# Graph layer with an LSTM-like cell: self edges folded into the own rows' scale, the other edges listed anew, two gathers per tile

## The chip, the cores and the metric

The program runs on one core of one Trainium2 chip. The metric is the device time of one execution in microseconds (us); the smaller the better. The engines are named as in the profile: PE is TensorE, DVE is VectorE, ACT is ScalarE, POOL is GpSimd, SP is SyncE, which issues the plain transfers.

## What is computed

10,000 nodes with 512 features each and a list of 20,000 edges (`src`, `dst`), sorted by `dst`. Of the 20,000, 10,000 are self edges (`src == dst`), which the inputs add for every node; the graph layer then adds one more loop for each node by itself. Counted from the inputs. Cut to what matters:

```
def _L0_gnn_ref(x, W, b, gamma, beta, edge_index):
    loops = jnp.arange(N)
    src = jnp.concatenate([edge_index[0], loops])
    dst = jnp.concatenate([edge_index[1], loops])
    deg = segment_sum(ones, dst)
    dinv = rsqrt(deg)
    norm = dinv[src] * dinv[dst]
    for l in range(3):
        h = x @ W[l].T
        agg = segment_sum(h[src] * norm[:, None], dst) + b[l]
        mean, var = jnp.mean(agg, axis=0), jnp.mean((agg - mean) ** 2, axis=0)
        x = relu(gamma[l] * (agg - mean) * rsqrt(var + 1e-5) + beta[l])
    return x

x = x + _L0_gnn_ref(_layernorm(x), W, b, gamma, beta, stack([src, dst]))
x = x + _L0_ffn_ref(_layernorm(x)[None], ...)[0]     # a recurrent cell with four gates over the 10,000 rows
```

So a self edge of node n adds `h[n] * dinv[n]**2` to row n of `agg`, as the added loop does.

## The kernel before, in words

Nodes lie in 79 tiles of 128 rows (`USED`), edges in 157 edge tiles of 128 edges each (`LAST_EDGE_TILE` is 156). Three parts follow one another.

**The tables** (`graph_tables`). SP loads the edge list. DVE makes one-hot matrices of the destinations, eight edge tiles at a time in 20 halves (L158, L161), and PE sums their products into the degrees (L213). DVE and POOL then work out for every node tile `first_edge_tile`, the first edge tile that has edges of it, and `more_edge_tiles`, how many more it has than the window of three (L166 to L186, with one reduction over partitions on POOL, L111). The square root of the degrees is on ACT (L199), the reciprocal on DVE.

**The graph layers** (`graph_layers`). Stage `inputs` takes the 79 tiles once: SP loads the rows (L337), DVE measures and normalises them (L436, L444), PE turns them (L766) and multiplies them with the first layer's weights in three products of split precision (L778), ACT scales the result by `dinv` and stages it (L656), SP stores it in `table` in device memory (L341). ACT (in `inputs`) or DVE (later) keeps the same rows scaled a second time in `rows` (`own`): that is the added loop's term. SP's stream has the load of tile n+4 and the store of tile n one behind the other, each with a wait. Then for each of three layers stage `edges` goes over the 79 tiles:

- POOL (`fetch`) reads `first_edge_tile`, waits for a free slot, copies the three source numbers of every partition to `sources` (L391), waits for the copy and issues three indirect gathers of 128 rows of 2 KB from `table` (L394). Gathers and choices have two slots (`q`). If `more_edge_tiles` is above 0 a loop gathers the rest one by one (L406).
- DVE (`build`) reads both numbers, and makes the 0/1 matrices `choose` of 128 x 128 for the three edge tiles (L473, L476), two tiles ahead of `total`.
- PE (`sum_edges`) multiplies `choose` with `gathered` into `sum_ps`, one fp32 matmul per edge tile, each two entries in the trace (L791, rest L801).
- DVE (`total`, L495) scales the sum, adds `rows` and writes `summed`; PE turns it (L811), one tile behind; ACT copies it into `rows` (L698); DVE measures mean and variance of a quad of tiles (`measure_quad`, L504).

Between layers, `coefficients` and `products` do the normalisation and the next layer's product in much the same way as `inputs`.

**The recurrent part** (`gates_and_cell`), from about 2,117 us to the end, is not touched by the change.

The semaphore `sum_done` counts finished sums; `fetch`, `build` and `total` of a slot wait for it:

```
pool.wait_ge(sum_done, done + 1)
nc.gpsimd.tensor_copy(sources[:, q, :], t.src_i[:, bass.ds(first, WINDOW)]).then_inc(source_ready, 1)
hold(pool, source_ready, done + 1, passed)
for s in range(WINDOW):
    nc.gpsimd.indirect_dma_start(out=gathered[:, q, s, :], in_=table[:, :],
        in_offset=bass.IndirectOffsetOnAxis(ap=sources[:, q, s:s + 1], axis=0)).then_inc(fetched[q][s], 16)
```

## Time and profile before

| what | value |
|---|---|
| median of 3 runs | 4616.21 us (4610.74 to 4618.01) |
| the profiled execution's own time | 4609.66 us |
| its span, first to last instruction | 4607.7 us |
| mean granted TensorE clock | 0.98 |
| PE / DVE / ACT / POOL busy | 4142.8 / 2616.7 / 1716.6 / 976.2 us |
| tables, until SP's first load of weights | 0 to 53.9 us |
| stage `inputs` | 53.9 to 391.8 us |
| stage `edges`, first to last `total`, of the three layers | 412.4 to 778.8, 1039.6 to 1405.0, 1653.8 to 2018.3 us |

A busy share is an average over parts with different limits; what one stage is worth is read from the waits in that stage. In a timeline, a row gives start, duration, engine, line, operation, what is written from what, and in brackets how long the engine idled before and what released it ("issue": nothing that the profile shows, the instruction stream itself among it).

### The profile page before, as it was taken

The page shows a single profiled execution, that of the slowest core. Times are in us where ns is not written, and L with a number is a line of the kernel's source. Part 1 is how long each engine was busy: PE and PEld are TensorE (multiplying, and loading weights), DVE is VectorE, ACT ScalarE, POOL GpSimd, SP SyncE. Part 2 cuts the span into 40 slices and gives each one's busy share as a digit, 9 for nine tenths or more (in the row PEclk, how much of TensorE's full clock was granted, in tenths as well). Part 3 has the DMA queues.
Part 4 walks back from the last instruction along what each step waited for, and adds up shares of the span by engine and source line. Part 5 has one row for each costly group of instructions (what it writes and reads, how often), then busy time and mean ns, then how long its engine had stood idle before and what let it go on. Part 6 is the DMA issues. An engine that isn't in the chain of part 4 may idle for free.

```text
span 4607.7 us, 71615 instructions
## 1 busy us (share of the span) xinstructions
PE 4142.8 (90%) x17067; PEld 2934.8 (64%) x17068; DVE 2616.7 (57%) x6334; ACT 1716.6 (37%) x3820; POOL 976.2 (21%) x1168
## 2 busy tenths in 40 slices
PE   4887887988888988865999999999999999999997
PEld 3664333862336833334888888888888788888886
DVE  6553444544445544456878776555555466666665
ACT  2552111641114621145555554333333244444443
POOL 0003664006661046632000000000000011111110
PEclk9999999999999999997999999999999999999999
DMA  1444664225662245656233232222222144444442
GB/s 59 132 132 137 169 170 132 93 96 169 171 169 93 93 146 168 171 182 223 111 115 124 111 116 107 79 79 79 79 79 79 62 136 137 137 138 139 137 138 92
DMA packets 208340, 574.09 MB, mean 125 GB/s; under 512 B 29860, under 2 KB 38400, under 8 KB 188080
## 3 DMA queue, kind: packets, MB, share of 16 engines
q1 hardware_dynamic: 149104, 379.67, 23.4%
q0 software_dynamic: 59200, 194.03, 14.9%
q8 instruction: 11, 0.18, 0.0%
q14 instruction: 25, 0.20, 0.0%
HBM read 366.72 MB, written 206.86 MB: 124 GB/s over the span
## 4 chain that ended last, share of the span: by engine, by line
PE 52%; DVE 1%; issue 0%; POOL 0%; DMA 0%; ACT 0%; SPq 0%; POOLq 0%; DVEq 0%; ACTq 0%
PE cell_ps L1582 22%; PE gate_ps L1561 19%; PE cell_ps L1589 9%; PE x_turn_ps L1550 1%; PE turn_all_ps L1573 1%; PE gate_ps L1568 0%; DMA zin<-w_c_in 0%; PE x_turn_ps L1568 0%; PE turn_all_ps L1568 0%; POOL before L1027 0%; PE cell_ps L1661 0%; DVE state_weights_low L1276 0%; DMA ce_gnn<-table 0%; ACT state_weights_high L1448 0%; POOL gates L1027 0%
## 5 line engine op out<-in xcount | busy, mean ns | idle before, releaser
L791 PE MATMUL sum_ps<-gathered,choose 128*128 128x512 f32 x1422 | 802.9, 649 | 202.1 <-DMA gathered<-table,sources 186.4
L1582 PE MATMUL cell_ps<-state_weights_high,h_high 128*128 128x512 f32 x2528 | 913.3, 402 | 9.6 <-DVE state_weights_low L1276 7.8
L394 POOL DMA_INDIRECT gathered<-table,sources x711 | 686.3, 965 | 349.1 <-POOL sources L391 192.1
L1582 PE MATMUL cell_ps<-state_weights_low,h_high 128*128 128x512 f32 x1856 | 726.9, 392 | 0.0
L1589 PE MATMUL cell_ps<-state_weights_high,h_low 128*128 128x512 f32 x1856 | 661.0, 391 | 0.0
L791 PEld LDWEIGHTS sum_ps<-gathered,choose 128*128 128x128 f32 x1422 | 216.6, 190 | 647.2 <-DMA gathered<-table,sources 627.4
L1468 ACT ACTIVATE gates<-before 128x384 f32<-128x384 f32 x632 | 332.5, 526 | 755.1 <-DVE before L1310 743.1
L1582 PEld LDWEIGHTS cell_ps<-state_weights_high,h_high 128*128 128x128 f32 x2528 | 476.1, 188 | 125.6 <-issue 8.4
L1561 PE MATMUL gate_ps<-x_weights_high,ce_x_high 128*128 128x512 f32 x1264 | 514.9, 407 | 11.6 <-DVE x_weights_low L1276 11.6
L698 ACT ACTIVATE rows<-turn_ps 128x512 f32 (+1 forms) x237 | 141.6, 597 | 995.0 <-PE turn_ps L811 995.0
L1561 PE MATMUL gate_ps<-x_weights_low,ce_x_high 128*128 128x512 f32 x1264 | 500.1, 396 | 0.0
L1561 PE MATMUL gate_ps<-x_weights_high,ce_x_low 128*128 128x512 f32 x1264 | 499.3, 395 | 0.0
L778 PE MATMUL z_ps<-gnn_weights_high,gnn_high 128*128 128x512 f32 x948 | 383.5, 405 | 21.9 <-DVE gnn_low L460 21.2
L495 DVE SCALAR_TENSOR_TENSOR summed<-sum_ps,publish_scale,rows 128x512 f32<-128x512 f32 x237 | 177.8, 750 | 386.3 <-PE sum_ps L791 386.3
L1589 PEld LDWEIGHTS cell_ps<-state_weights_high,h_low 128*128 128x128 f32 x1856 | 348.5, 188 | 75.7
L1582 PEld LDWEIGHTS cell_ps<-state_weights_low,h_high 128*128 128x128 f32 x1856 | 349.9, 189 | 59.8
L1184 POOL TENSOR_TENSOR ce_gnn<-ce_gnn,ce_x 128x512 f32<-128x512 f32 x79 | 103.4, 1310 | 1319.7 <-DMA ce_x<-x_in 1310.1
L778 PE MATMUL z_ps<-gnn_weights_high,gnn_low 128*128 128x512 f32 x948 | 376.7, 397 | 0.0
L778 PE MATMUL z_ps<-gnn_weights_low,gnn_high 128*128 128x512 f32 x948 | 376.4, 397 | 0.0
L1270 DVE TENSOR_TENSOR zin<-gate_ps,gate_bias 128x512 f32<-128x512 f32 x316 | 218.5, 691 | 265.9 <-PE gate_ps L1561 263.0
L1310 DVE TENSOR_TENSOR before<-cell_ps,zin 128x512 f32<-128x512 f32 x316 | 217.8, 689 | 258.6 <-PE cell_ps L1589 239.1
L1310 DVE TENSOR_TENSOR before<-cell_ps,inputs 128x512 f32<-128x512 f32 x316 | 217.9, 690 | 134.1 <-PE cell_ps L1589 134.1
(191 smaller groups left out, 5624.7 us busy)
## 6 DMA issues: line engine op xcount, KB each, us to landing
table<-stage SPq DMA_DIRECT2D x316, 256.0 KB, 2.0
gate_in<-zin SPq DMA_DIRECT2D x79, 1024.0 KB, 3.9
inputs<-gate_in SPq DMA_DIRECT2D x79, 1024.0 KB, 4.8
ce_gnn<-table SPq DMA_DIRECT2D x79, 256.0 KB, 2.9
residual<-ce_gnn SPq DMA_DIRECT2D x79, 256.0 KB, 4.0
res<-residual SPq DMA_DIRECT2D x79, 256.0 KB, 2.7
rows_in<-x_in SPq DMA_DIRECT2D x78, 256.0 KB, 2.7
ce_x<-x_in SPq DMA_DIRECT2D x79, 224.0 KB
```

The costliest lines, as they stand in the source:

```text
L394: nc.gpsimd.indirect_dma_start(out=gathered[:, q, s, :], out_offset=None, in_=table[:, :], in_offset=bass.IndirectOffsetOnAxis(ap=sources[ ...
L495: nc.vector.scalar_tensor_tensor(summed[:, q, :], sum_ps[q][:, :], dinv(n), t.rows[:, n, :], ALU.mult, ALU.add).then_inc(summed_ready, 1)
L698: nc.scalar.activation(t.rows[:, n, :], turn_ps[q][:, :], ACT.Copy).then_inc(turned_read, 1)
L778: last = nc.tensor.matmul(z_ps[q][:, :], rows[:, q, k * P:(k + 1) * P], weights[:, k, :], start=(k == 0 and part == 0), stop=(k == KT - 1 ...
L791: return nc.tensor.matmul(sum_ps[q][:, :], choose[:, q, s, :], gathered[:, q, s, :], start=(s == 0), stop=(s == WINDOW - 1), skip_group_ch ...
L1184: nc.gpsimd.tensor_tensor(gnn[:, q, :], gnn[:, q, :], xin[:, q, :], ALU.add).then_inc(sum_ready, 1)
L1270: nc.vector.tensor_tensor(zin[:, q, j * D:(j + 1) * D], gate_ps[j % 2][:, :], bias[:, j, :, :].rearrange("p g u -> p (g u)"), ALU.add).the ...
L1310: nc.vector.tensor_tensor(before[:, j, :, :].rearrange("p g u -> p (g u)"), cell_ps[j][:, :], given[:, q, j * D:(j + 1) * D], ALU.add).the ...
L1468: nc.scalar.activation(gates[:, j, 0:3, :], before[:, j, 0:3, :], ACT.Sigmoid).then_inc(gates_ready, 1)
L1561: last = nc.tensor.matmul(gate_ps[j % 2][:, :], rows[:, q, k * P:(k + 1) * P], weights[:, k, j, :, :].rearrange("p g u -> p (g u)"), start ...
L1582: last = nc.tensor.matmul(cell_ps[j][:, :], h_high[:, kt, :], weights[:, kt, j, :, :].rearrange("p g u -> p (g u)"), start=(kt == 0 and pa ...
L1589: return nc.tensor.matmul(cell_ps[j][:, :], h_low[:, kt, :], weights_high[:, kt, j, :, :].rearrange("p g u -> p (g u)"), start=False, stop ...
```

## The change

**Self edges.** `graph_tables` marks the edges with `src != dst` (`kept_rows`). The degree matmul gets a second half of columns: `high_hot` times `self_edge`, made by ACT, eight small activations per half. Its sums are the self edges of each node, `loops`; plus one, times `publish_scale`, they are `own_scale`, by which `own` now scales the own rows. So self edges need no gather.

**The list.** PE works out for each kept edge its place among the kept ones (prefix sums by four small matmuls). POOL writes the pairs (source, destination) of 128 edges at a time with an indirect transfer to that place in one of four lists in device memory, 157 scatters of 128 pairs of 8 bytes: 32 in `graph_tables`, 125 in stage `inputs`. Scatter j waits until scatter j-4 has landed. Edges that are not kept go to a place behind the list. After 14 quads of `inputs` SP loads the four lists (8 transfers), after 15 quads DVE joins them by three maxima over 128 x 512, PE turns them, and DVE and POOL work out `first_edge_tile` and `more_edge_tiles` (`edge_tables`), the steps that stood in `graph_tables` before.

**Gathers.** The kept list has 10,000 edges, and the window is two. POOL copies the source numbers of all 79 tiles once, in a loop behind `edge_tables`. `gathered`, `choose` and `dst_in_tile` have four slots; the fourth of `gathered` lies in `stage`. POOL's 79 calls of `fetch` are written out (no loop), PE's go in a loop of four. By the inputs, three tiles of 79 need one edge tile more than the window, before as after.

The core of the diff:

```diff
-WINDOW = 3
+WINDOW = 2
+LISTS = 4
+EARLY_SCATTERS = 32
+def scatter(nc, pool, t, edge_lists, first, last, passed):
+    for j in range(first, last):
+        k = j % LISTS
+        if j >= LISTS:
+            hold(pool, t.scattered[k], 16 * (j // LISTS), passed)
+        nc.gpsimd.indirect_dma_start(
+            out=edge_lists[k][:, :], out_offset=bass.IndirectOffsetOnAxis(ap=t.place[:, j:j + 1], axis=0),
+            in_=t.pairs[:, j * 2:j * 2 + 2], in_offset=None,
+        ).then_inc(t.scattered[k], 16)
...
+            pool.wait_ge(t.blanked, 16 * LISTS)
+            pool.wait_ge(listable, 1)
+            scatter(nc, pool, t, edge_lists, 0, EARLY_SCATTERS, passed)
...
+            nc.vector.tensor_tensor(kept_rows[:, :, :], edge_f[:, 0:2, :], edge_f[:, 2:4, :], ALU.not_equal
+                                    ).then_inc(floats, 1)
...
+            dve.wait_ge(placed, 1)
+            step(nc.vector.tensor_scalar(place[:, :], place_ps[:, :], trash[:, :], None, ALU.subtract))
+            step(nc.vector.tensor_tensor(place[:, :], place[:, :], kept[:, :], ALU.mult))
+            step(nc.vector.tensor_scalar(place[:, :], place[:, :], trash[:, :], None, ALU.add))
+            nc.vector.tensor_copy(t.place, place[:, :]).then_inc(listable, 1)
...
+            act.wait_ge(selves, 1)
+            with act.Fori(0, EDGE_TILES // 16) as i:
+                for half in range(2):
+                    first = i * 16 + half * 8
+                    act.wait_ge(hot, i * 4 + half * 2 + 2)
+                    for k in range(8):
+                        last = nc.scalar.activation(high_hot[:, half, k, 1, :], high_hot[:, half, k, 0, :], ACT.Copy,
+                                                    scale=self_edge[:, bass.ds(first + k, 1)])
+                    last.then_inc(self_hot, 1)
...
                     pe.wait_ge(hot, i * 4 + half * 2 + 2)
+                    pe.wait_ge(self_hot, i * 2 + half + 1)
                     for k in range(8):
-                        last = nc.tensor.matmul(degree_ps[:, :], low_hot[:, half, k, :], high_hot[:, half, k, :],
+                        last = nc.tensor.matmul(degree_ps[:, :], low_hot[:, half, k, :],
+                                                high_hot[:, half, k, :, :].rearrange("p s n -> p (s n)"),
                                                 start=False, stop=False)
...
+            rows_ahead(0, SORTED_AT - 1)
+            sp.wait_ge(listed_ready, LISTS)
+            for k in range(LISTS):
+                sp.wait_ge(t.scattered[k], 16 * len(range(k, LAST_EDGE_TILE + 1, LISTS)))
+                for g, blocks in ((0, P), (1, EDGE_TILES - P)):
+                    sp.dma_start(partial[k][0:blocks, g * 2 * P:(g + 1) * 2 * P], edge_lists[k][...]
+                                 ).then_inc(listed_loaded, 16)
+            rows_ahead(SORTED_AT - 1, QUADS - 1)
...
+            scatter(nc, pool, t, edge_lists, EARLY_SCATTERS, LAST_EDGE_TILE + 1, passed)
+            pool.wait_ge(list_tables, 4)
+            nc.gpsimd.partition_all_reduce(reduced, candidates, P, bass.bass_isa.ReduceOp.max).then_inc(list_reduced, 1)
+            pool.wait_ge(list_tables, 6)
+            with pool.Fori(0, USED) as n:
+                first = nc.gpsimd.value_load(t.first_edge_tile[0:1, bass.ds(n, 1)], ...)
+                nc.gpsimd.tensor_copy(sources[:, bass.ds(n, 1), :], t.src_i[:, bass.ds(first, WINDOW)]
+                                      ).then_inc(source_ready, 1)
+            pool.wait_ge(source_ready, USED)
...
-                first = nc.gpsimd.value_load(t.first_edge_tile[0:1, bass.ds(n, 1)], ...)
-                pool.wait_ge(sum_done, done + 1)
-                nc.gpsimd.tensor_copy(sources[:, q, :], t.src_i[:, bass.ds(first, WINDOW)]).then_inc(source_ready, 1)
-                hold(pool, source_ready, done + 1, passed)
+                first = nc.gpsimd.value_load(t.first_edge_tile[0:1, n:n + 1], ...)
+                hold(pool, sum_done, done + 1, passed)
                 for s in range(WINDOW):
                     nc.gpsimd.indirect_dma_start(
-                        out=gathered[:, q, s, :], out_offset=None, in_=table[:, :],
+                        out=gathered[r][:, s, :], out_offset=None, in_=table[:, :],
...
-                dve.wait_ge(sum_done, done + 3)
+                dve.wait_ge(sum_done, done + RING + 1)
...
-                nc.vector.tensor_scalar(t.rows[:, n, :], stage[:, r, :], dinv(n), None, ALU.mult).then_inc(owned, 1)
+                nc.vector.tensor_scalar(t.rows[:, n, :], stage[:, r, :], own_scale(n), None, ALU.mult).then_inc(owned, 1)
...
+                for part in ((0, SORTED_AT), (SORTED_AT, QUADS)):
+                    with dve.Fori(*part) as i:
+                        for r in range(RING):
+                            tile(i, r, i * RING + r)
+                    if part[0] == 0:
+                        edge_tables()
```

**Places in the order of instructions.** POOL, one tile of stage `edges` in the kernel before: from the load of `first_edge_tile` over copy and gathers to the branch over the extra gathers.

```order
L389 TENSOR_LOAD first_edge_tile
L389 ISA x2
L390 ISA
L391 ISA [waits gl_sum_done]
L391 COPY sources<-src_i 128x3
L394 DMA gathered<-table,sources 128x512 [waits gl_source_ready]
L394 DMA gathered<-table,sources 128x512 x2
L398 REGISTER_ALU
L398 TENSOR_LOAD more_edge_tiles
L398 ISA x2
L399 COMPARE_AND_BRANCH
```

The same place in the changed kernel; 79 such pieces follow one another within a layer.

```order
L478 TENSOR_LOAD first_edge_tile
L478 ISA x2
L39 REGISTER_ALU
L481 DMA gathered<-table,sources 128x512 [waits gl_sum_done]
L481 DMA gathered<-table,sources 128x512
L485 TENSOR_LOAD more_edge_tiles
L485 ISA x2
L486 COMPARE_AND_BRANCH
```

The copy and the wait for `source_ready` are gone, one gather of three is gone, and the first gather itself now waits for the slot.

DVE in stage `inputs`, changed kernel, between the loop over the first 15 quads and the loop over the rest: the first half of `edge_tables` (`rows` is where the lists and the scratch lie, `weight_ps` holds the turned list).

```order
L689 TENSOR_TENSOR rows<-rows 128x512 [waits gl_listed_loaded]
L689 TENSOR_TENSOR rows<-rows 128x512
L689 TENSOR_TENSOR rows<-rows 128x512 [waits gl_list_step]
L694 CAST src_i<-weight_ps 128x160 [waits gl_list_step,gl_list_turned]
L695 COPY dst_f<-weight_ps 128x160
L696 TENSOR_REDUCE rows<-rows 128x2
L697 TENSOR_SCALAR rows<-rows 128x256
L698 TENSOR_TENSOR rows<-rows 128x256 [waits gl_list_step]
L699 TENSOR_REDUCE rows<-rows 128x2 [waits gl_list_step]
L700 TENSOR_SCALAR rows<-rows 128x2 [waits gl_list_step]
L702 TENSOR_SCALAR rows<-rows 128x80 [waits gl_list_step]
```

All of it stands in DVE's own stream, so the measuring and normalising of the tiles behind it come after it. Before, the steps from the first reduction on stood at the end of the tables.

## Rows read from the trace of the kernel before

**Rows 1.** The page's part 2: POOL's busy tenths in 40 slices of the span.

```profile
POOL 0003664006661046632000000000000011111110
```

**Rows 2.** Windows, first to last `total`: PE, PEld, DVE, ACT, POOL busy, clock, DMA, GB/s.

```profile
412.41:777.00 364.59, 298.44 (x780) 110.26 (x780) 169.99 (x312) 45.99 (x77) 243.04 (x315) 0.99 0.60 170
...
sum 1094.48, PE 897.06 PEld 330.87 DVE 508.34 ACT 137.97 POOL 725.34; mean PE 299.02 PEld 110.29 DVE 169.45 ACT 45.99 POOL 241.78
```

**Rows 3.** Waits from 1100 to 1400 us: waiter, releaser, total, times, longest.

```profile
PEld sum_ps L791 <- DMA gathered<-table,sources: 167.8, 188, 1.9
DVE summed L495 <- PE sum_ps L791: 92.1, 63, 5.4
```

**Rows 4.** Timeline of one tile in stage `edges`, 1200 to 1206 us: start, duration, engine.

```profile
1200.45 0.75 DVE L495 SCALAR_TENSOR_TENSOR summed<-sum_ps,publish_scale,rows 128x512 f32<-128x512 f32 x1 [1.25 <-PE sum_ps L791]
...
1200.80 0.20 POOL L391 COPY sources<-src_i 128x3 int32 x1
...
1201.82 0.97 POOL L394 DMA_INDIRECT gathered<-table,sources  x1 [0.82 <-POOL sources L391]
...
1202.24 0.23 DVE L473 TENSOR_SCALAR dst_in_tile<-dst_f,node_base 128x3 f32 x1 [1.04 <-issue]
1202.50 0.56 DVE L476 TENSOR_TENSOR choose<-iota,dst_in_tile 128x384 f32<-128x384 f32 x1
1202.98 0.69 DVE L504 BATCH_NORM_STATS2 gnn_stats<-rows  x1
1203.10 0.95 POOL L394 DMA_INDIRECT gathered<-table,sources  x1 [0.30 <-issue]
...
1204.35 0.95 POOL L394 DMA_INDIRECT gathered<-table,sources  x1 [0.30 <-issue]
...
1205.31 0.19 POOL L391 COPY sources<-src_i 128x3 int32 x1
```

**Rows 5.** Timeline of PE in stage `edges`, 1667 to 1670 us, where its gathers had landed.

```profile
1667.49 1.12 PE L801 MATMUL sum_ps<-stage,extra_choose 128*128 128x512 f32 x2 [1.89 <-DMA stage<-table,extra_source]
...
1668.45 1.02 PE L791 MATMUL sum_ps<-gathered,choose 128*128 128x512 f32 x2
...
1669.31 0.60 PE L811 MATMUL turn_ps<-ident,summed 128*128 128x128 f32 x4
...
1669.74 1.05 PE L791 MATMUL sum_ps<-gathered,choose 128*128 128x512 f32 x2
```

**Rows 6.** DVE at layer 1's start: two `build` in a row, then one behind `total`.

```profile
404.36 0.56 DVE L476 TENSOR_TENSOR choose<-iota,dst_in_tile 128x384 f32<-128x384 f32 x1
406.02 0.23 DVE L473 TENSOR_SCALAR dst_in_tile<-dst_f,node_base 128x3 f32 x1 [1.10 <-issue]
...
413.79 0.23 DVE L473 TENSOR_SCALAR dst_in_tile<-dst_f,node_base 128x3 f32 x1 [0.63 <-issue]
```

**Rows 7.** Timeline of the tables, 0 to 53 us.

```profile
8.99 1.23 DVE L158 TENSOR_TENSOR low_hot<-iota,dst_low 128x1024 bf16<-128x1024 f32 x1 [0.35 <-DVE dst_high L152]
...
12.88 0.71 PE L213 MATMUL degree_ps<-high_hot,low_hot 128*128 128x80 bf16 x8 [1.16 <-DVE high_hot L161]
...
46.42 0.41 DVE L166 TENSOR_REDUCE tile_max<-edge_f 128x2 f32<-128x256 f32 x1
...
52.21 0.22 DVE L189 TENSOR_SCALAR degree<-degree_ps 128x80 f32<-128x80 f32 x1
52.47 0.27 ACT L199 ACTIVATE degree<-degree 128x80 f32<-128x80 f32 x1 [50.39 <-DVE degree L189]
```

**Rows 8.** Waits in stage `inputs`, 100 to 380 us.

```profile
DVE row_stats L436 <- DMA rows_in<-x_in: 113.0, 70, 2.8
```

**Rows 9.** Line 394, all gathers: duration min/median/max; issue to landing.

```profile
L394 POOL DMA_INDIRECT gathered<-table,sources x711: 941/949/1297, 404.2 to 2012.8; - x178
...
DMA to landing us min/median/max: 3.2/3.6/4.5
```

**Rows 10.** DMA queue in 0 to 54 us, where all packets are small: count, MB, share.

```profile
q1 hardware_dynamic: 376, 0.16, 1.1%
```

More of the change, by code:

```diff
@@ L305, in graph_layers @@
         source_ready = sem("gl_source_ready")
-        fetched = [[sem(f"gl_fetched{q}{s}") for s in range(WINDOW)] for q in range(2)]
+        fetched = [[sem(f"gl_fetched{r}{s}") for s in range(WINDOW)] for r in range(RING)]
         choose_ready = sem("gl_choose_ready")
@@ L415, in _ @@
                 hold(pool, weights_turned, l * KT + 2 * KT, passed)
-                with pool.Fori(0, USED // 2) as i:
-                    for q in range(2):
-                        fetch(l, i * 2 + q, i, q)
-                fetch(l, USED - 1, USED // 2, 0)
+                for n in range(USED):
+                    if n == RING - 1:
+                        hold(pool, owned, l * USED + USED + RING, passed)
+                    fetch(l, n, n % RING)
         @block.vector
@@ L687, in inputs @@
                     tile(0, r, r)
-                with act.Fori(1, QUADS) as i:
-                    for r in range(RING):
-                        tile(i, r, i * RING + r)
+                for part in ((1, QUADS - 1), (QUADS - 1, QUADS)):
+                    with act.Fori(*part) as i:
+                        for r in range(RING):
+                            tile(i, r, i * RING + r)
+                    act.wait_ge(list_tables, 6)
                 for n in range(LATE, USED):
@@ L789, in window @@
                 def window(s):
[L790 to L791 removed]
+                    pe.wait_ge(fetched[r][s], (l * USES[r] + i) * 16 + 16)
+                    return nc.tensor.matmul(sum_ps[q][:, :], choose[:, r, s, :], gathered[r][:, s, :],
                                             start=(s == 0), stop=(s == WINDOW - 1), skip_group_check=True)
@@ L827, in tile @@
                     product(0, n, r)
-                with pe.Fori(0, QUADS) as i:
-                    for r in range(RING):
-                        tile(r, i * RING + r)
+                for part in ((0, SORTED_AT), (SORTED_AT, QUADS)):
+                    with pe.Fori(*part) as i:
+                        for r in range(RING):
+                            tile(r, i * RING + r)
+                    if part[0] == 0:
+                        pe.wait_ge(list_joined, 1)
+                        for v, side in enumerate((listed_src, listed_dst)):
+                            for g, blocks in ((0, P), (1, EDGE_TILES - P)):
+                                at = v * EDGE_TILES + g * P
+                                last = nc.tensor.transpose(weight_ps[0][:, at:at + blocks], side[0:blocks, g, :],
+                                                           t.ident[0:blocks, 0:blocks])
+                        last.then_inc(list_turned, 1)
                 for n in range(LATE, USED):
```

296 lines of the change are left out of this document (191 added, 105 removed).

## The prediction

> **What bounds the kernel now.** I read the page's slices first: POOL works in three stretches of the span and hardly elsewhere [rows 1]. These are the `edges` stages, the only place where gathers are issued; the part behind 2,117 us is not touched, so whatever the change brings or costs lies in the first 2,100 us. Next the windows: from the first to the last `total` the three layers take 1094.5 us for 3 x 78 tiles, **4.68 us a tile**, with PE busy for 82% of it, DVE for 46%, POOL for 66%, and the DMA engines for 60% [rows 2]. By the shares PE looks nearest to the limit. The waits say otherwise: PE's weight loads wait for gathers, 167.8 us in 300 us, and DVE waits for PE's sums [rows 3]; nobody waits long for anyone but the gathers. The timeline shows why. POOL copies at 1200.80, starts its three gathers at 1201.82, 1203.10 and 1204.35, and copies again at 1205.31, the instant its third gather ends [rows 4]: a cycle of 4.51 us in which POOL never waits for others. Its "busy" leaves out 0.82 us behind each copy and 0.30 us ahead of each further gather. **POOL's issue is the bound**, and the 4.68 us are these 4.51 plus the three tiles per layer with an extra gather and the first tile's latency.
>
> **Stage `edges`, term by term.**
> POOL loses the copy with what lies behind it (1201.82 - 1200.80 = 1.02 us) and one gather (0.95 + 0.30 = 1.25). Left are two gathers, 2 x 1.25 = **2.50 us** a tile. The two loads of table values and the branch do not add to this as long as they run beside a gather; before, all of them lie within the 0.96 us from the third gather's start to the next copy [rows 4].
> PE, when it does not wait: a matmul of 128 x 512 fp32 goes in 0.96 (1667.49 to 1668.45) or 0.86 us (to 1669.31), the four transposes in 0.43 (to 1669.74) [rows 5]. Two matmuls and the transposes: 0.96 + 0.86 + 0.43 = **2.25 us**.
> DVE: nothing of it goes but a third of `choose`. The 0.56 us for 384 columns, next instruction 0.48 us on, become about 0.35. From the start of `total` to `dst_in_tile` go 1.79 us, 0.75 of it `total`, 1.04 idle ("issue"): the loads of two table values. Then 0.26 to `choose`, 0.35, and 0.69 for the statistics [rows 4]. If nothing overlaps that is 1.79 + 0.26 + 0.35 + 0.69 + about 0.1 = **3.2 us**. If the stream of instructions runs ahead of the engine, as POOL's does, the 1.79 begins while the statistics still run; then the stream itself is the limit: 1.79 + 0.26 + 0.28 for the branch (two `build` in a row take 1.66 us from `choose` to the next `dst_in_tile` [rows 6], against 0.75 + 0.63 = 1.38 behind a `total` in the same written-out code) + about 0.3 for the two counters: 2.6 us. So DVE's instruction stream, which was hidden, is late next, between 2.6 and 3.2.
> I take **2.9 us** a tile, with the extras (their gathers can now be issued up to four tiles ahead): between DVE's two ends, as the trace shows overlap on POOL and around `choose` but no DVE value load beside work. Gain (4.68 - 2.90) x 234 = **-416 us**. DMA moves 512 KB in 2.9 us, 181 GB/s against 170 now at a share of 0.60 [rows 2]: no limit. The first gather of each layer comes 1.02 us earlier and the window is full 1.25 us sooner: 3 x -2.3 = **-7 us**. Three tiles a layer still need an extra gather, so that term stays.
>
> **The tables.** Removed from here: 46.42 to 52.21, 5.8 us [rows 7]. Added ahead of the hot loop: compare, sums, prefix matmuls and four steps on `place`, some eight small DVE instructions of 0.2 to 0.4 us, less four copies that go: +1.9. The loop of 20 halves takes (46.42 - 8.99) / 20 = 1.87 us a half, all DVE [rows 7]. Now ACT stands between DVE and PE: eight activations of 128 x 80 at 0.27 = 2.2 us, and PE's 0.71 for eight matmuls grows to about 1.0 with double the columns. With two buffers a slot's round is DVE 1.87 + ACT 2.2 + PE 1.0 + three hand-overs 0.3 = 5.4 us for two halves: 2.7 a half, 20 x (2.7 - 1.87) = +16.6. Behind the last half ACT and PE come after DVE where PE alone came: +1.7. Sum +1.9 + 16.6 - 5.8 + 1.7 = **+14 us**. The 32 early scatters run beside it from about 11 us; at a gather's 1.25 us they end at 51, ahead of the head's new end near 68, so they cost nothing up to 57 / 32 = 1.8 us each. Gathers that ran beside DVE's two-input `choose` took 0.94 to 1.30 us [rows 9], so even at the maximum the cover holds, 1.6 x 32 = 51 us.
> The Trainium skill ("GPSIMD Engine Reference", Key points) says that GpSimd shares its SBUF interfaces with VectorE and contends with instructions that read two SBUF inputs; the hot loop is made of these. By that rule the early scatters are slower than the gathers and may end the head, which would make this term larger; the row shows a third at most.
>
> **Stage `inputs`.** DVE waits 113.0 us for the row loads [rows 8]: the ring load, measure, normalise, turn, product, publish, store, load is closed, so anything in it is paid. Three additions. (a) 125 scatters at 1.25 us, over about 38 tiles: each brings 8 descriptors to every DMA engine. Small packets cost 0.011 x 16 x 54 / 376 = 0.025 us [rows 10]; 8 of them delay a load by 0.2 us, on every second tile of the ring: **+4 us**; at the cost of full 2 KB packets four times that. They end near 68 + 156 = 224 us, long before SP asks for them near 300, if a scatter takes under 1.85 us. (b) SP's 8 list loads in the ring: **+3**. (c) `edge_tables` on DVE: three maxima at 0.7 (the price of `total`), turning on PE 0.9, two copies 0.4, and the 5.8 us moved here: **+9**. POOL's 79 copies run under the rest of `inputs` and the reload of weights, 90 us; at under 0.96 us each, as two loads and a branch take now, they are covered.
>
> **Sum**: -416 - 7 + 14 + 4 + 3 + 9 = **-393 us**. The profiled execution took 4609.66 us; the median of the runs is 6.6 us higher, and I give the time against the median: 4616.2 - 393 = 4223. A difference under about 0.2% (9 us) could not be told from none.
>
> **Rivals.**
> 1. *DVE does not overlap* (3.2 to 3.3 us a tile). For it: the 1.04 us of idle time stand behind `total` in every tile. Against: `choose` and the statistics follow without a gap although a branch lies between. Time: 4223 + 0.35 x 234 = 4305.
> 2. *Everything overlaps*, POOL's 2.50 us bound again: 4223 - 0.35 x 234 = 4141. For it: POOL's copy starts at its gather's end [rows 4].
> 3. *The scatters are slow*: each waits for the landing of the fourth before it, and a gather lands 3.6 us after issue [rows 9], so 0.9 us would be hidden; at 3 us each they end at 68 + 375 = 443 us, SP stands from 300 on, +140: 4363. Nothing of before shows an indirect write to memory; its ends are 1.25 (a gather) and 3.6 us (no overlap at all), which gives +218.
> 4. *POOL's written-out code starves it*, the case that ends **slower than before**. Before, a loop of two tiles is run 39 times; now each of 79 tiles a layer has its own code and jumps over its extra part. If each such jump cost POOL a stall, its cycle would be 2.50 plus the stall; the other terms sum to +23, so the change loses from (4.68 - P) x 234 < 23, P above 4.58 us, a stall of 2.1 us. At P = 5: 4616 + 75 + 23 = 4714. Against it: the same jump within the loop fits into 0.96 us with two loads [rows 4], and DVE's written-out `build` behind `total` idles 0.63 us [rows 6] where the loop's idles 1.04 [rows 4]. The Trainium skill ("Runtime: NRT & Kernel Launch", Instruction fetch mechanics) says that fetching runs on in sequence and that a taken branch stalls only where its target lies outside the fetched pages. By that rule these short jumps cost nothing, and the jump back of each layer falls where POOL waits anyway.
> 5. *The list does not shrink*: with self edges left in, the window of two would need an extra gather in nearly each tile. Counted from the inputs, 10,000 of 20,000 edges are self edges and three tiles need an extra; hardly possible.
>
> **How the numbers follow.** Forecast (2.7 to 3.1 us a tile) 0.55; rival 1 0.18; rival 2 0.13; rival 3 0.08; rival 4 0.03; a mix of smaller mishaps 0.03. The range takes in rivals 1 and 2 with some of the head's uncertainty: 4135 to 4325. Faster by over 0.2%: all but rival 4 and a little of the rest, 0.95; within 0.2% 0.01; slower 0.04.
>
> **What would show it.** Right: in the three windows 2.9 us a tile, POOL's gathers in pairs 1.25 us apart with idle time before the first, idle time of DVE before `total` near zero; the hot loop at 2.7 us a half; the first weight load near 68 us; one gap of about 9 us on PE after tile 60 of `inputs`. Wrong: gathers back to back at 2.5 us a tile (rival 2); SP idle at the list loads (rival 3); POOL idle for "issue" over 1 us in each tile with PE waiting for gathers (rival 4).

## The result and the profile after

Before 4613.48 us (median of 4 runs, 4609.07 to 4618.01), after **4339.68 us** (median of 4, 4336.39 to 4344.98): ratio 0.9408, 95% interval 0.9391 to 0.9424. The change gains 274 us where 393 were forecast, and 4340 us lies above the range (4135 to 4325). The direction was right, the size was not.

Where the difference lies is read from the first weight load of each layer on SP's queue and from the first and last `total` of each layer. The view of line 398 of the kernel after gives the loads: the first column of times is the first start, 84.3 us; the register steps of the loop stand ahead of layer 2's load, at 509.0 us.

```profile
L398 SPq DMA_DIRECT2D stage<-gnn_w_in x12: 332/352/432, 84.3 to 1007.0; - x12
L398 SPq FUSED_REGOPS  x8: 37/37/37, 509.0 to 1006.8; - x8
```

Windows from the first to the last `total` of each layer, after (columns as in [rows 2]):

```profile
528.60:766.10 237.50, 191.20 (x630) 91.53 (x628) 157.79 (x313) 45.98 (x77) 150.65 (x158) 1.00 0.62 174
1024.60:1263.90 239.30, 191.12 (x630) 91.97 (x628) 158.57 (x313) 45.98 (x77) 151.70 (x160) 1.00 0.61 173
1511.80:1743.20 231.40, 191.38 (x629) 92.36 (x628) 159.37 (x312) 45.99 (x77) 149.87 (x160) 1.00 0.63 178
sum 708.20, PE 573.70 PEld 275.86 DVE 475.73 ACT 137.96 POOL 452.22; mean PE 191.23 PEld 91.95 DVE 158.58 ACT 45.99 POOL 150.74
```

With the same points of the kernel before, the span divides so (profiled executions of 4607.7 and 4335.9 us; `edges` from the first to the last start of `total`, where the first window of [rows 2] ends 1.8 us early; the -7 us forecast for the layers' starts are split into three):

| stretch | before | after | difference | forecast |
|---|---|---|---|---|
| start to first weight load (`graph_tables`) | 53.9 | 84.3 | +30.3 | +14 |
| first to second weight load (`inputs`) | 337.9 | 424.9 | **+87.0** | +16 |
| second load to first `total` | 20.6 | 19.5 | -1.1 | -2.3 |
| the three `edges`, 234 tiles | 1096.3 | 708.2 | -388.1 | -416 |
| all between and behind | 3099.0 | 3099.0 | 0.0 | -4.6 |
| sum | 4607.7 | 4335.9 | -271.8 | -393 |

The `edges` give nearly what was forecast, 708.2 / 234 = 3.03 us a tile against 2.90. The miss of 121 us lies in `inputs` with 71, in the `edges` with 28, in the head with 16, and with 6 in the other two rows.

**A pass of `edges`.** The timeline from 639 to 652 us, four tiles, one pass of DVE's loop, where [rows 4] showed the tile before (the first `total` of the pass starts at 639.03):

```profile
640.73 0.23 DVE L561 TENSOR_SCALAR dst_in_tile<-dst_f,node_base 128x2 f32 x1 [0.94 <-PE sum_ps L926]
...
641.73 0.69 DVE L592 BATCH_NORM_STATS2 stage<-rows  x1 [0.30 <-issue]
642.34 0.73 DVE L583 SCALAR_TENSOR_TENSOR summed<-sum_ps,publish_scale,rows 128x512 f32<-128x512 f32 x1
...
645.29 0.73 DVE L583 SCALAR_TENSOR_TENSOR summed<-sum_ps,publish_scale,rows 128x512 f32<-128x512 f32 x1
...
646.73 0.23 DVE L561 TENSOR_SCALAR dst_in_tile<-dst_f,node_base 128x2 f32 x1 [0.70 <-issue]
646.99 0.42 DVE L564 TENSOR_TENSOR choose<-iota,dst_in_tile 128x256 f32<-128x256 f32 x1
...
647.46 0.69 DVE L592 BATCH_NORM_STATS2 stage<-rows  x1
...
647.64 0.94 POOL L481 DMA_INDIRECT stage<-table,sources  x1 [0.94 <-PE sum_ps L926]
648.07 0.73 DVE L583 SCALAR_TENSOR_TENSOR summed<-sum_ps,publish_scale,rows 128x512 f32<-128x512 f32 x1
...
648.88 0.95 POOL L481 DMA_INDIRECT stage<-table,sources  x1 [0.30 <-issue]
...
651.30 0.75 DVE L583 SCALAR_TENSOR_TENSOR summed<-sum_ps,publish_scale,rows 128x512 f32<-128x512 f32 x1 [0.27 <-issue]
```

From `total` to `total` DVE needs 3.31, 2.95, 2.78 and 3.23 us, 12.27 us for the pass or **3.07 us a tile**, and this pattern repeats through layer 1 (in layer 3 the passes take about 11.9 us). The shortest round, 2.78 us (645.29 to 648.07), has only one gap: 0.70 us ahead of `dst_in_tile` ("issue"), the place of DVE's two value loads. The longer rounds lie around the turn of the loop and have further gaps: 0.27 us ahead of `total`, 0.30 ahead of the statistics, 0.94 instead of 0.70 ahead of `dst_in_tile`. The profile puts that last gap down to PE's sum, but the count that `build` waits for is lower than the one `total` has just waited for; so it is DVE's own stream too. In these rows DVE waits for no other engine; POOL does, for PE's sums. Before, the roles were the other way round [rows 3, 4]. The waits of the stretch from 560 to 740 us agree: PE's weight loads no longer wait for gathers, PE waits for DVE's `choose`.

```profile
PEld sum_ps L926 <- issue: 62.3, 160, 1.2
PE sum_ps L926 <- DVE choose L564: 36.5, 57, 1.0
```

**`inputs`.** The transfers between 110 and 310 us, where the late scatters run; first the kernel before, then after. The columns of a queue are packets, MB and the time of the packets as a share of 16 engines; an issue line ends with the median us to landing.

```profile
q1 hardware_dynamic: 14400, 26.22, 40.7%
...
rows_in<-x_in SPq DMA_DIRECT2D x50, 256.0 KB, 2.7
```

```profile
q1 hardware_dynamic: 9616, 17.50, 54.8%
q0 software_dynamic: 3399, 0.12, 1.4%
...
table<-stage SPq DMA_DIRECT2D x33, 256.0 KB, 5.5
rows_in<-x_in SPq DMA_DIRECT2D x33, 256.0 KB, 6.2
edge_list<-rows POOLq DMA_INDIRECT x105, 6.1
```

In 200 us 33 tiles come through instead of 50. The scatters are 0.12 MB, and the time of their own packets is 1.4%. But SP's packets, of the same size as before, take twice as long: 0.548 x 16 x 200 / 9616 = 0.182 us each, against 0.407 x 3200 / 14400 = 0.090. A row load lands after 6.2 us instead of 2.7, and the scatters themselves queue behind one another; line 49, all scatters (duration, idle time, landing):

```profile
L49 POOL DMA_INDIRECT edge_list<-rows x157: 952/958/1708, 11.7 to 316.6; - x157
...
  DMA edge_list<-rows: 89.2, 56
...
DMA to landing us min/median/max: 3.5/5.4/9.9
```

The waits from 110 to 400 us show who pays: the row that was the bound of the stage before [rows 8].

```profile
DVE row_stats L523 <- DMA rows_in<-x_in: 159.4, 51, 8.2
```

**The tables.** One pass of the hot loop, two halves (31.65 to 38.59, 6.94 us; forecast 5.4):

```profile
31.65 1.22 DVE L200 TENSOR_TENSOR low_hot<-iota,dst_low 128x1024 bf16<-128x1024 f32 x1 [2.96 <-PE degree_ps L257]
...
33.72 1.28 ACT L224 ACT_TABLE_LOAD   x1 [1.50 <-DVE high_hot L203]
...
35.02 4.14 ACT L224 ACTIVATE high_hot<-high_hot,self_edge 128x80 bf16<-128x80 bf16 x16
...
37.20 1.25 PE L257 MATMUL degree_ps<-high_hot,low_hot 128*128 128x160 bf16 x8 [3.67 <-ACT high_hot L224]
...
38.59 1.22 DVE L200 TENSOR_TENSOR low_hot<-iota,dst_low 128x1024 bf16<-128x1024 f32 x1 [2.96 <-PE degree_ps L257]
```

ACT loads its function table in every pass, 1.28 us, although each activation of the loop is the same copy. The forecast had no such term.

### The profile page after: what moved, and what is told of

Same layout as the page of the kernel before. It is cut to its first block, busy times and chain, and to the rows that moved or that the text cites. A ratio compares the mean times of both kernels' runs of the same rounds, so it can differ in the third digit from the quotient of the medians.

```text
span 4335.9 us, 70589 instructions
## 1 busy us (share of the span) xinstructions
PE 3864.3 (89%) x16607; PEld 2916.2 (67%) x16608; DVE 2589.7 (60%) x6347; ACT 1772.0 (41%) x3990; POOL 875.1 (20%) x938
## 4 chain that ended last, share of the span: by engine, by line
PE 56%; DVE 1%; issue 0%; POOL 0%; DMA 0%; ACT 0%; SPq 0%; POOLq 0%; DVEq 0%; ACTq 0%
PE cell_ps L1728 23%; PE gate_ps L1707 20%; PE cell_ps L1735 10%; PE x_turn_ps L1696 1%; PE turn_all_ps L1719 1%; PE gate_ps L1714 0%; PE x_turn_ps L1714 0%; PE turn_all_ps L1714 0%; DMA zin<-w_c_in 0%; PE cell_ps L1807 0%; POOL before L1173 0%; DMA ce_gnn<-table 0%; DVE state_weights_low L1422 0%; ACT state_weights_high L1594 0%; POOL gates L1173 0%
## 5 line engine op out<-in xcount | busy, mean ns | idle before, releaser
L481 POOL DMA_INDIRECT gathered<-table,sources x360 | 347.6, 966 | 685.0 <-issue 637.9
L926 PE MATMUL sum_ps<-gathered,choose 128*128 128x512 f32 x720 | 364.4, 628 | 104.5 <-DVE choose L564 82.9
L912 PE MATMUL z_ps<-gnn_weights_high,gnn_high 128*128 128x512 f32 x948 | 393.3, 415 | 21.7 <-DVE gnn_low L547 21.4
L912 PE MATMUL z_ps<-gnn_weights_low,gnn_high 128*128 128x512 f32 x948 | 386.6, 408 | 0.0
L1609 ACT ACTIVATE squashed<-state 128x128 f32<-128x128 f32 x632 | 196.7, 311 | 247.9 <-DVE state L1447 247.1
L926 PEld LDWEIGHTS sum_ps<-gathered,choose 128*128 128x128 f32 x720 | 124.0, 192 | 239.5 <-issue 154.3
```

The source lines that it names most:

```text
L481: nc.gpsimd.indirect_dma_start(out=gathered[r][:, s, :], out_offset=None, in_=table[:, :], in_offset=bass.IndirectOffsetOnAxis(ap=sources[ ...
L912: last = nc.tensor.matmul(z_ps[q][:, :], rows[:, q, k * P:(k + 1) * P], weights[:, k, :], start=(k == 0 and part == 0), stop=(k == KT - 1 ...
L926: return nc.tensor.matmul(sum_ps[q][:, :], choose[:, r, s, :], gathered[r][:, s, :], start=(s == 0), stop=(s == WINDOW - 1), skip_group_ch ...
L1609: nc.scalar.activation(squashed[:, j, :], state[:, C, j * P:(j + 1) * P], ACT.Tanh).then_inc(squash_ready, 1)
```

## The experiments

Unless the text says otherwise, an edit is to the kernel after. "Inputs" is the stretch from the first to the second weight load, "edges" first to last `total` of each layer; after has 424.9 and 237.5, 239.3, 231.4 us.

### What slows `inputs`

**e1: self edges' entries are skipped.** All places behind the list are out of bounds, so the transfer drops them: half of the 8-byte writes.

```diff
             in_=t.pairs[:, j * 2:j * 2 + 2], in_offset=None,
+            bounds_check=EDGE_TILES * P - 1, oob_is_err=False,
         )
```

> The scatters skip the pairs of self edges (their place lies beyond a bound), so half of the 8-byte writes are gone while POOL issues as many scatters as in the changed kernel. Result unchanged. Theory A (the small writes themselves slow every other transfer in stage inputs, which took 424.9 us against 337.9): about half of the 87 us comes back, some 35 to 45 us, and row loads land in about 4 us instead of 6.2 while scatters run. Theory B (POOL's making of descriptors, or a port it shares, is what slows the stage, whatever is written): nothing comes back, within 8 us.

Measured: 4327.2 us (0.9383, 0.9367 to 0.9398). Inputs 505.0 - 84.3 = 420.7, 4 us less; the row loads land in 6.0 us. The median of the runs is 12 us below the change's. With the late scatters as they are in the change, this stretch reads from 407 to 428 us in the kernels below, so the 4 us are not clear of that. Half of the 87 us did not come back: the price doesn't go by the number of writes alone.

**e2: the 125 late scatters are left out** (nothing of the edges of tiles 32 and up gets into the list; SP's wait counts the early ones).

> Leaves out the 125 scatters of stage inputs, so the lists hold only the edges of the first 32 columns and the sums are short of the rest; the gathers stay as many. Theory A and B alike: inputs takes 337.9 us plus what edge_tables and the list loads cost, 10 to 16, so about 350, and the kernel about 4265. If inputs still takes over 400, it is not the scatters.

**e3: the late scatters write 512 bytes for each edge**, to tensors of their own (the lists lack those edges, as in e2).

```diff
-            out=edge_lists[k][:, :], ...
-            in_=t.pairs[:, j * 2:j * 2 + 2], in_offset=None,
+            out=(edge_lists[k] if j < EARLY_SCATTERS else t.wide[k])[:, :], ...
+            in_=t.pairs[:, j * 2:j * 2 + 2] if j < EARLY_SCATTERS else t.pairs[:, 0:P], in_offset=None,
```

> The 125 late scatters write rows of 512 bytes to tensors of their own instead of 8 bytes to the lists (which so lack these edges). 64 times the bytes, the same number of writes. Theory A1 (it is their being small, or crowded into one short stretch of memory, that makes them dear): the stage gets faster than the changed kernel's 424.9, under 390. Theory A2 (each write costs, whatever its size) or B: 425 to 450.

Measured: inputs 433.9 - 84.1 = **349.8** without the late scatters, 437.8 - 84.3 = **353.5** with wide ones. So the late scatters cost 75 us, and writes of 64 times as many bytes cost 4. Row loads land in 2.7 and 2.8 us. The times of the whole (4335.1 and 4336.1 us) say nothing: with the short lists most entries are blank, and the edges get slower (258 to 263 us a layer; 249 to 255 in e5, e6 and e12); that was not foreseen, and why was not looked into.

Small and side by side were still one thing. Three runs separate them, each with the late scatters to tensors of their own, as e3: **e5** writes rows of 64 bytes, side by side; **e6** writes the 8 bytes 512 bytes apart; **e12** 64 bytes apart. e6 and e12 differ from e3 in these lines (64.0 or 8.0) and in writing two values instead of 128:

```diff
+            nc.vector.tensor_scalar(t.far, place[:, :], 64.0, None, ALU.mult).then_inc(listable, 1)
...
+            out_offset=bass.IndirectOffsetOnAxis(ap=(t.place if j < EARLY_SCATTERS else t.far)[:, j:j + 1], axis=0),
```

> The 125 late scatters write rows of 64 bytes, side by side, to tensors of their own instead of 8 bytes side by side to the lists (which so lack these edges; the sums are wrong and stage edges is not to be read). Read is stage inputs, 424.9 us with 8 bytes and 353.7 with 512. If it is writes that share a piece of memory of some 64 bytes which make the stage slow: like 512 bytes, 350 to 365. If every write below 512 bytes is dear by itself: like 8 bytes, 410 to 430.

> The 125 late scatters write 8 bytes as in the changed kernel, but each to a place 512 bytes from its neighbour's (place times 64, in tensors of their own, so the lists lack these edges). Read is stage inputs alone. Theory crowding (8-byte writes of one scatter fall side by side and wait for one another): 350 to 370 us. Theory smallness (a write of 8 bytes is dear wherever it goes): 410 to 430 us.

> As the run with 8-byte writes 512 bytes apart, but 64 bytes apart (the late scatters write to tensors of their own, so the lists hold only the edges of the early ones; the stages edges are not to be read). Theory A (writes are dear to each other only where several fall within the same 64 bytes): inputs 350 to 360 us as at 512 bytes, row loads 2.7 to 3. Theory B (they are dear within the same 512 bytes, eight of them here): inputs over 390 us, row loads over 4.5. In between would mean that it depends on how many fall together.

Measured (one execution each): inputs 437.7 - 84.2 = 353.5 (e5), 441.3 - 84.6 = 356.7 (e6), 436.3 - 84.4 = 351.9 (e12). All three are as fast as without scatters to within 7 us. The transfers of e12 from 110 to 310 us:

```profile
q1 hardware_dynamic: 14112, 25.70, 38.9%
q0 software_dynamic: 3456, 0.12, 1.4%
...
rows_in<-x_in SPq DMA_DIRECT2D x49, 256.0 KB, 2.7
wide<-rows POOLq DMA_INDIRECT x108, 2.3
```

The same 0.12 MB of 8-byte writes in about as many packets as after, yet a scatter lands in 2.3 us instead of 6.1, and SP's packets take 0.088 us. **What is dear is writes of one scatter packed side by side, 8 bytes apart, in device memory**, up to eight of them to 64 bytes in the list. 64 bytes apart is enough to be rid of it; distances in between were not tried. It isn't their size, and their number alone doesn't explain it. One thing these runs do not part: with the distance the whole stretch that a scatter covers grows too, from about 0.5 KB for its kept edges to about 4 KB in e5 and e12. So it may be the shared 64 bytes or the short stretch as a whole. The Trainium skill ("DMA: Bandwidth & Descriptors", Specifications) gives 512 bytes as the least transfer for line rate and says that below it the DMA engine does read-modify-write. If that were what makes the stage slow, e5, e6 and e12 should suffer too; their inputs lie only 2 to 7 us above those without scatters, so here the measurement decides.

**e9: the same lists, written in another order.** It also tests the last doubt, that the tensors of their own made e3, e5, e6 and e12 fast. Edge tiles 0 to 127 are taken by row: one scatter writes one edge of each of 128 edge tiles, so its writes land some 64 kept edges (512 bytes) apart, in the same four lists; joined, they have the same content. It contains e1's and e4's edits.

```diff
+        c, e = j + P, j - (LAST_EDGE_TILE + 1 - P)
+        place, pair = ((t.place[:, c:c + 1], t.pairs[:, c * 2:c * 2 + 2]) if e < 0 else
+                       (t.row_place[:, e:e + 1], t.row_pairs[:, e * 2:e * 2 + 2]))
...
+            dve.wait_ge(in_rows, 1)
+            nc.vector.tensor_copy(t.row_place, row_place_ps[:, :]).then_inc(listable, 1)
...
+            nc.tensor.transpose(row_place_ps[:, :], place[:, 0:P], t.ident[:, :]).then_inc(in_rows, 1)
```

> ACT's table loaded once ahead of its loop (as in the run with that alone), the entries of self edges skipped, and the scatters of edge tiles 0 to 127 taken by row instead of by column: one scatter writes one edge of each of 128 edge tiles, so that its 8-byte writes lie some 64 kept edges (about 512 bytes) apart, with no byte more than the change writes. Theory A (what is dear is many 8-byte writes side by side in one scatter): the inputs (first to second weight load) fall from 424.9 us to 350 to 360, row loads from 6.2 to about 3 us, the start to the first weight load stays near 72 to 74, the edges near 236 us a layer; the kernel takes 4255 us (4240 to 4270). Theory B (the wide and the far apart writes were cheap because they went to tensors of their own, or because nothing near them was read later): the inputs stay over 405 and the kernel takes about 4320.

Measured: **4253.9 us** (0.9229, 0.9216 to 0.9241; 4255 was expected). Line 52, all scatters of e9, then SP's line 415:

```profile
L52 POOL DMA_INDIRECT edge_list<-rows x157: 969/972/1682, 12.4 to 237.7; - x157
...
  DMA edge_list<-rows: 6.5, 18
```

```profile
L415 SPq DMA_DIRECT2D stage<-gnn_w_in x12: 333/352/432, 72.4 to 923.4; - x12
L415 SPq FUSED_REGOPS  x8: 37/37/37, 422.8 to 923.3; - x8
```

Inputs 422.8 - 72.4 = 350.4 us, row loads 2.7 us; the scatters wait 6.5 us for one another, not 89.2, and end at 238 us instead of 317. Against e4, which has its head, the kernel is 75.6 us faster. The cleanest pair for `inputs` is e1 and e9: the same entries to the same places, shared out over the same four lists, 420.7 us by column and 350.4 by row. The cause, crowded writes within a scatter, holds in the kernel itself.

### The tables

**e4: one activation of the same function ahead of ACT's loop.**

```diff
             act.wait_ge(selves, 1)
+            nc.scalar.activation(self_warm[:, 0:1], self_edge[:, 0:1], ACT.Copy)
             with act.Fori(0, EDGE_TILES // 16) as i:
```

> One small Copy activation ahead of ACT's loop over the hot halves, so that the table load stands ahead of the loop and not in it, ten times 1.28 us. Result unchanged. If ACT's round is what the loop waits for, as the timeline shows, the head shrinks by about 10 x 1.3 = 13 us from 84.3 to 71, and the kernel by as much. If DVE or POOL's scatters held the head, nothing.

Measured: 4329.5 us (0.9385, 0.9369 to 0.9401). The first weight load starts at 71.5 instead of 84.3 us, 12.8 less, ten loads of 1.28. ACT's line in the timeline shows no load any more, and the idle time left is the wait for DVE:

```profile
24.21 4.14 ACT L226 ACTIVATE high_hot<-high_hot,self_edge 128x80 bf16<-128x80 bf16 x16 [1.53 <-DVE high_hot L204]
29.88 2.38 ACT L226 ACTIVATE high_hot<-high_hot,self_edge 128x80 bf16<-128x80 bf16 x9 [1.53 <-DVE high_hot L204]
```

### DVE in `edges`

**e7: DVE's two value loads stand ahead of `total` instead of behind it.** If the instruction stream can run ahead of the engine, they now go beside the statistics.

```diff
+                    known = numbers(n + 2)
                     total(l, n, r % 2)
-                    build(l, n + 2, (r + 2) % RING)
+                    build(l, n + 2, (r + 2) % RING, known)
```

> DVE's two loads of table values for build(n+2) stand ahead of total(n) in its stream instead of behind it, in the loop and the first quad. Same work, result unchanged. In the changed kernel DVE idles 0.70 us between total and dst_in_tile in each tile of 3.03 us. If DVE's stream is the bound and its loads can run beside the statistics, most of the 0.70 goes: 0.4 to 0.6 us x 228 tiles = 90 to 135 us, until POOL's 2.5 us bind. If loads wait wherever they stand: within 20 us.

Measured: 4399.4 us (0.9540, 0.9524 to 0.9556), **slower** than after by 60 us; edges 263.2, 264.4, 261.9. The gap has moved ahead of `total` and has grown:

```profile
642.46 0.69 DVE L596 BATCH_NORM_STATS2 stage<-rows  x1
644.25 0.75 DVE L587 SCALAR_TENSOR_TENSOR summed<-sum_ps,publish_scale,rows 128x512 f32<-128x512 f32 x1 [1.10 <-issue]
644.92 0.22 DVE L565 TENSOR_SCALAR dst_in_tile<-dst_f,node_base 128x2 f32 x1
```

The theory fell: from the start of the statistics to `total` go 1.79 us; beside 0.69 us of statistics the loads gain nothing. Behind `total` the idle time is only 0.70 us, though; what else of the loads' time lies there beside `total`, or why it differs, these rows don't tell.

**e8: two tiles ahead instead of four.** `sum_done` starts at 2, so that gathers and `choose` may lead by two tiles as before the change.

```diff
-                pe.sem_inc(sum_done, RING)
+                pe.sem_inc(sum_done, 2)
...
-                dve.wait_ge(sum_done, done + RING + 1)
+                dve.wait_ge(sum_done, done + 3)
```

> sum_done starts at 2 instead of 4, so POOL and DVE may run only two tiles ahead of PE, as before the change; the four slots are there but two are used. Result unchanged. If the gain is one gather less and no copy, the time hardly moves, but the gather's 3.6 us from issue to landing then stand in the cycle: issue 1.25, landing 3.6, two sums 1.9 over two tiles come to 3.4 us a tile, 0.3 to 0.5 more than now, 80 to 120 us. If the four slots are worth nothing: within 10 us.

Measured: 4438.1 us (0.9629, 0.9613 to 0.9645); edges 274.8, 275.3, 274.4, 3.52 us a tile. Without the lead PE waits for gathers again, from 560 to 740 us:

```profile
PEld sum_ps L926 <- DMA gathered<-table,sources: 58.2, 63, 1.3
```

So of the 388 us gained in `edges`, 0.49 x 234 = 116 are given by the two further slots (98 in the time of the whole). The rest is left to two gathers for three and the copy that is gone; no run separates these two.

**e10: the count of further edge tiles is not read**, on DVE, POOL and PE, and the branch on it goes (this leaves out the edges beyond two edge tiles, in three node tiles).

```diff
-                more = nc.vector.value_load(t.more_edge_tiles[0:1, bass.ds(n, 1)], ...)
...
-                with dve.If(more > 0):
-                    ...
```

> The count of further edge tiles is not read by DVE, POOL and PE, and the branch on it goes (this leaves out the edges of the few tiles that reach beyond two edge tiles). Theory A (DVE is the bound of the edges, and the 0.70 us in which it issues nothing between total and build is the two value loads and their registers): half of the 0.70 goes, the edges fall from 3.03 to 2.7 us a tile (213 us a layer) and the kernel by 70 to 85 us to about 4260. Theory B (the 0.70 us is one wait for the engine to drain, whatever the number of loads): 3.0 us a tile, no change beyond 15 us. Rival (POOL's written-out code is next, at 2.5 and more): it would show as PE waiting for gathered rows, and stop the fall at about 2.8.

Measured: 4200.8 us (0.9111, 0.9097 to 0.9125). Edges 197.9, 196.3, 200.6, 594.8 us in all, **2.54 us a tile**: 0.49 less, more than half of the 0.70. DVE's idle time ahead of `dst_in_tile` shrinks to 0.22 us, its waits turn to PE, and PE's to gathers (540 to 700 us):

```profile
600.80 0.23 DVE L546 TENSOR_SCALAR dst_in_tile<-dst_f,node_base 128x2 f32 x1 [0.22 <-issue]
```

```profile
PEld sum_ps L899 <- DMA gathered<-table,sources: 41.7, 50, 1.3
```

Theory B is out: the gap is not one fixed wait. How much belongs to the load and how much to the branch was not separated, nor DVE from POOL and PE, and the extra gathers of nine tiles are in the 0.49 too. (14 us of the gain are in inputs, 410.5 us; the unchanged inputs of e7, e8 and e10 read 407 to 411 where after has 425 and e4 428. As long as the writes crowd, this stretch isn't steady from kernel to kernel; against e2's 349.8 the late scatters cost 58 to 78 us in these.)

**e11: e9, and the targets relative to their tile are made once.** POOL works them out for all 79 tiles in the loop in which it copies the source numbers, so `build` loses one value load and one instruction for each tile (they are kept in BF16).

```diff
                 nc.gpsimd.tensor_copy(sources[:, bass.ds(n, 1), :]..., t.src_i[:, bass.ds(first, WINDOW)])
+                nc.gpsimd.tensor_tensor(dst_in_tile[:, bass.ds(n, 1), :]..., t.dst_f[:, bass.ds(first, WINDOW)],
+                                        t.node_base[:, bass.ds(n, 1)].to_broadcast([P, WINDOW]),
+                                        ALU.subtract).then_inc(source_ready, 1)
...
-                first = nc.vector.value_load(t.first_edge_tile[0:1, bass.ds(n, 1)], ...)
...
-                nc.vector.tensor_scalar(dst_in_tile[:, q, :], t.dst_f[:, bass.ds(first, WINDOW)], ...
```

> The run before last's kernel (table once, skipped and spread scatters), and the targets relative to the tile made once for all 79 tiles by POOL beside its copies of the source numbers (in BF16), so that DVE's build has one value load and one instruction less in each layer. Theory A (DVE's stream bounds the edges): 0.26 us of the instruction and 0.35 us of a value load go, 2.45 to 2.7 us a tile and 195 to 213 us a layer against 236; POOL's second operation on each of 79 tiles costs 0.3 to 0.6 us, 25 to 45 us before the first gather; together the kernel takes 4165 to 4215 us, against 4255 for the run without it. Theory B (two more engines stand just behind DVE, POOL at 2.5 to 2.9): the edges stop at 2.9 a tile, the kernel at 4250 to 4270.

Measured: **4180.3 us** (0.9067, 0.9054 to 0.9079), 159 us below the change. Edges 205.8, 208.6, 208.3, or 622.7 / 234 = 2.66 us a tile. The second operation costs 17 us between the second weight load and the first `total` (424.4 to 460.9 against 422.8 to 442.5). Waits from 500 to 650 us:

```profile
PEld sum_ps L945 <- DMA gathered<-table,sources: 32.2, 46, 1.2
...
DVE summed L601 <- PE sum_ps L945: 14.3, 25, 2.7
DVE choose L581 <- issue: 12.4, 56, 0.2
```

DVE idles 0.2 us ahead of `choose` and now waits for PE, which waits for gathers: DVE is no longer alone at the limit.

## Why the prediction was wrong, point by point

- **`inputs`, (a) the scatters: the step that failed.** It priced a scatter's 8 packets on each DMA engine at 0.025 us each, "+4 us", and bounded it by "the cost of full 2 KB packets four times that". Measured: e2 puts it at 75 us (58 to 78 over all kernels with these scatters). The packets' own time was priced too high if anything: 8 x 0.025 = 0.2 us on each engine for a scatter, where the profile has 0.014 x 16 x 200 us over 105 scatters and 16 engines, 0.03 us. What the step didn't have is that crowded writes slow SP's packets, from 0.090 to 0.182 us. The upper end, 16 us, was taken from transfers of whole rows of 2 KB; no row of before holds crowded small writes, and they deserved a far wider end. The idea that a scatter's delay is its own traffic was the error, not the arithmetic.
- **(b) list loads, (c) `edge_tables`: +3 and +9.** Right: SP's eight loads take 3.94 us, `edge_tables` holds DVE from 424.29 to 434.20, 9.9 us. Together 12; e2's inputs are 349.8 against 337.9 before.
- **Rival 3** foresaw slow scatters, and they are: 316.6 - 86.4 over 124 intervals is 1.86 us each, at its limit of 1.85. But it looked for the price in the wrong place, SP standing at the list loads. SP gets there at 406.7 us, 90 us after the last scatter, because `inputs` itself is late. It named the instruction and missed the mechanism.
- **The tables, +14 against +30.3.** 12.8 us are the table load in each pass of ACT's loop (e4). With it gone the load starts at 71.5, where 68 was said; the rest is a round of 5.67 us in e4 (22.12 to 27.79) where 5.4 was forecast: PE's 1.25 us instead of 1.0. That the early scatters don't matter held: POOL idles 25.27 us before `inputs`. On the rule that the prediction takes from the Trainium skill ("GPSIMD Engine Reference", Key points), that GpSimd contends with VectorE's instructions of two SBUF inputs, the trace agrees: of the 32 early scatters the 14 that ran beside none of DVE's comparisons took 0.95 to 0.96 us, and all nine that took longer, 1.23 to 1.71 us, ran beside them (nine more ran beside them at 0.95 to 0.97). It decided nothing for the time, since the last early scatter starts at 58.09 us.
- **`edges`, 2.90 against 3.03 us a tile.** Right in mechanism: DVE's stream is the bound, POOL waits. The 2.90 was a value picked between 2.6 and 3.2, not a sum. The shortest round is 2.78 us, but a pass of four takes 12.27 us, because the two rounds around the turn of DVE's loop, and the one behind them, are 0.2 to 0.5 us longer; the step had no term for that. Whether the jump itself causes them was not tested. The size is off by 0.13 x 234 = 30 us (28 in the table's windows). Of rival 1 ("does not overlap") half is true: value loads moved ahead of `total` don't go beside the engine's work to any profit (e7), yet in three rounds of four `choose` and the statistics follow without a gap.
- **Rival 2** (POOL at 2.50) is not reached after the change; with DVE relieved e10 comes to 2.54. **Rival 4** (POOL's written-out code starves it): the gathers of a pair start 1.24 to 1.48 us apart, POOL waits for PE; out. **Rival 5**: `choose` and gathers show two edge tiles; out.
- **The range** was built from the `edges` alone. The stage that the change added work to had a term known only by analogy, and nothing of that in the width: with 75 for 4 and 13 more for the table loads the forecast would have been 4307, and most of the rest is DVE's 28 us.

## To carry to other kernels

A small scatter isn't priced by its bytes or packets: look where its writes fall. If those of one scatter lie side by side, a few bytes apart, spread them (take the other axis, space the rows); for the same list it was worth some 70 us. When a term of a closed ring is known only by analogy, give it a wide upper end, since every microsecond in the ring is paid. And when an engine's stream becomes the bound, count its value loads and branches, and read a whole pass of its loop, not one tile: here one load with its branch, left out on three engines, was worth 113 us of `edges` over 234 tiles.

## What was not expected of the hardware

- 8-byte writes of one scatter side by side in device memory slow the plain transfers beside them: row loads 6.2 us instead of 2.7, table stores 5.5 instead of 2.0. At 64 bytes apart nothing of it is left (2.7 and 2.0). Why memory does this no run shows; why skipping half of the writes brings only 4 us of `inputs` (e1) is also open.
- In the records of `inputs` the granted clock fell with PE's work: 0.84 from 100 to 200 us and 0.89 from 200 to 300 in the kernel after, where PE was busy for 65 and 69% of the time, against 0.93 and 1.00 in e6, the lowest of the runs without crowded writes (PE busy for 82 and 85%), and 1.00 in e9 (87 and 86%). So the low clock came with PE's waits for rows. But it may have a share in the stage's length, which no run parts from the rest: PE was busy for 303.5 us of `inputs` against 276.0 before, with the same products.
- ACT's table load is put into a loop if the function isn't loaded ahead of it, even where every pass uses the same function: 1.28 us a pass. The Trainium skill ("ScalarE: Activation LUTs", What ACT_TABLE_LOAD costs) gives 1283 ns for a load and about as much again for draining. The trace agrees with the first (1.28 us, x10); e4 got back 12.8 us for ten, so a drain, if there is one, lay in ACT's wait for DVE here.
